# A two-block language-model tower: five engine loops written out, all semaphore targets constants

## The chip, the cores and the metric

The kernel runs on one core of a Trainium2 chip. The metric is device time in microseconds (us): the time of one execution, median over runs. Five engines work side by side and are tied together only by semaphores: PE (TensorE, matmuls), DVE (VectorE), ACT (ScalarE), POOL (GpSimd) and SP (SyncE, which here only starts transfers).

## The reference: what is computed

2 x 1024 token ids become a 2048 x 512 hidden state that passes one layer:

```
h = embed(x)                       # rows of a text table, or codebook rows times a projection
n = layernorm(h); g = n @ W_in.T   # 1024 gates per token
a = exp(-8*sigmoid(g[512:])*softplus(a_param)); b = sqrt(1-a*a)*sigmoid(g[:512])*n
h = h + scan(a, b)                 # h_t = a_t*h_(t-1) + b_t along each sequence
n = layernorm(h); w = top-2 of softmax(n @ G)          # 8 experts
h = h + sum_e w_e*(down_e(silu(gate_e n)*up_e n) + lora_B_e(lora_A_e n))
```

Matmul operands are split into a high and a low part, so each product is three matmuls (lines 281 to 283).

## The kernel before, in words

The 2048 tokens are cut into four blocks of 512 (block 0 to 3), each of four tiles of 128 tokens. Each engine has its own instruction stream, written by hand. Block 0's front part is straight-line code with the loading and splitting of the weights. The middle is a loop of two passes on each of PE, ACT, DVE and POOL (lines 561, 752, 1133, 1289); a pass with index i does the gates and the scan of block i+1, the experts of block i and the embedding of block i+2. The last blocks follow as straight-line code again, with the same helper functions. SP has a loop of 16 passes (line 272), one per output tile: wait until the tile is finished, start its transfer out.

In a loop the number that a semaphore has to reach depends on the pass, so it is computed into a register, and the wait compares with that register. In the trace such a target appears as a register instruction of the engine's queue (POOLq, DVEq, PEldq) ahead of the instruction that waits. Some helpers further carry `register_wait_ends(eng)` (line 245): a semaphore increment of its own that stands between the wait and the instruction that needed it. The helpers are shared, so these increments are also there in the straight-line parts. They stand in `statistics` on DVE (lines 770, 774), in `inverse_std` and `split_latents` on POOL (lines 1203, 1191, 1195) and in `experts` on PE (lines 432, 443).

The steps the prediction speaks of, in the order of one pass:

- `turn_back` (line 343, PE) transposes the scan's result into a bank; `mix_in` (line 793, DVE) adds it to the hidden state; `statistics` takes bn_stats (771) and bn_aggr (775); `inverse_std` (1204, 1207, POOL) makes 1/std; `norm_2` (798, DVE) normalises; `turn_2` (312, PE) transposes; ACT rounds to the high part (580) and `low_2` (805, DVE) takes the low part. PE may not transpose tiles 2 and 3 before the low part of tiles 0 and 1 has been taken, since they share two banks.
- `silu_up` (lines 932, 936, DVE), `weigh` (947, DVE), `high_prod` (652, ACT) and the low part (1230, POOL) prepare one chunk of the experts' product after another; PE's `down` (281 to 283 into `rows`) waits for POOL's part of each chunk.
- `finish` (952, DVE) adds the result, and SP sends the tile out (274).

Of the kernel before, what the change touches and what calls it, by code (L numbers as in the profile page):

```python
# [34 lines left out]
P = 128  # L35
T = 2048
# [22 lines left out]
def tower_program(nc, ids, tok_emb, codebook, proj, w_in, a_param, router, w_ffn,  # L59
                  identity, selector, rank, out):  # L60
    ctx = ExitStack()
    with ctx:
# [68 lines left out]
        ffn_in = [sem(f"ffn_in{n}") for n in range(7)]  # L131
        wait_carrier = sem("wait_carrier")

# [92 lines left out]
        def x1_buffers(b):  # L226


            return (x2_hi, x2_lo) if isinstance(b, int) and b == 0 else (xg_hi, xg_lo)

        def turn_1_bank(b, j):

            return rows[j - 2] if isinstance(b, int) and b == 0 and j >= 2 else turn[j % 2]

# [6 lines left out]
        def gu(w, c, g, k):  # L241
            at = GU + ((2 * c + g) * KC + k) * P
            return w[:, at:at + P]

        def register_wait_ends(eng):


            eng.sem_inc(wait_carrier, 1)

# [4 lines left out]
        def _(sp):  # L254
# [11 lines left out]
            for n in range(FW // PIECE):  # L266
# [4 lines left out]
                sp.dma_start(ffn_stage[n], w_ffn[:, piece(n)]).then_inc(ffn_in[n], 16)  # L271
            with sp.Fori(0, T // P) as t:
                sp.wait_ge(finished, t + 1)
                sp.dma_start(out[t], hidden[:, t, :]).then_inc(stored, 16)
# [4 lines left out]
        def _(pe):  # L279
# [17 lines left out]
            def project(b, j):  # L297

                pe.wait_ge(latent_T_ready, j // 2 + 1 if isinstance(b, int) and b == 0 else b + 2)
# [16 lines left out]
            def turn_1(b, j):  # L316


                if j >= 2 and not (isinstance(b, int) and b == 0):
# [27 lines left out]
            def gate(b, m):  # L347


                x_hi, x_lo = x1_buffers(b)  # L350
                if isinstance(b, int) and b == 0:
                    pe.wait_ge(win_hi_ready, m + 1)
# [4 lines left out]
                if m >= 4:  # L357
                    pe.wait_ge(tanh_done, 2 * KC * b + m - 3)
                elif not (isinstance(b, int) and b == 0):

# [60 lines left out]
            def experts(b, after_gates):  # L421
# [9 lines left out]
                pe.wait_ge(logits_copied, b + 1)  # L431
                register_wait_ends(pe)
                for j in range(TT):
# [8 lines left out]
                pe.wait_ge(routed, ROUTE * (b + 1))  # L442
                register_wait_ends(pe)
                for j in range(TT):
# [115 lines left out]
            pe.wait_ge(select_ready, 1)  # L560
            with pe.Fori(0, NB - 2) as i:
                gates(i + 1, True)
# [14 lines left out]
        def _(act):  # L577
# [22 lines left out]
            def gate_tanh(b, m):  # L600

                if not (isinstance(b, int) and b == 0):
                    act.wait_ge(scanned, KC * (b - 1) + m // 2 + 1)
# [147 lines left out]
            roots(0)  # L751
            with act.Fori(0, NB - 2) as i:
                gates(i + 1, True)
# [11 lines left out]
        def _(dve):  # L765
            def statistics(b, j, stats, moments, added, done):

                for t in (j, j + 1):
                    dve.wait_ge(added, TT * b + t + 1)
                    register_wait_ends(dve)  # L770
                    dve.bn_stats(stats[:, t, :], hidden[:, TT * b + t, :]).then_inc(done, 1)
                for t in (j, j + 1):
                    dve.wait_ge(done, 2 * (TT * b + j) + 1 + t - j)
                    register_wait_ends(dve)
                    dve.bn_aggr(moments[:, t, :], stats[:, t, :]).then_inc(done, 1)  # L775

            def embed(b, j):

                if isinstance(b, int) and b == 0:
                    dve.wait_ge(text_in_0[j // 2], ROWS_IN // 2)  # L780
# [29 lines left out]
            def norm_1(b, j):  # L810
                first = isinstance(b, int) and b == 0
                if first and j in (0, 2):
# [319 lines left out]

            with dve.Fori(0, NB - 2) as i:
                gates(i + 1, True)
# [35 lines left out]
        def _(pool):  # L1170
# [17 lines left out]
            def split_latents(b, slot):  # L1188
                pool.wait_ge(latents_in, ROWS_IN * b)
                pool.wait_ge(latents_turned, b + 1)  # L1190
                register_wait_ends(pool)
                raw = latents[:, slot, :, :]
                pool.tensor_copy(latent_parts[:, :, 0:Q], raw).then_inc(latents_split, 1)
                pool.wait_ge(latents_split, 2 * b + 3)
                register_wait_ends(pool)
                pool.tensor_tensor(latent_parts[:, :, Q:2 * Q], raw,
# [3 lines left out]
            def inverse_std(b, moments, rstd, stats_done, done, count, first=0, last=TT):  # L1200

                pool.wait_ge(stats_done, 2 * (TT * b + last))
                register_wait_ends(pool)
                pool.tensor_scalar(rstd[:, first:last, :], moments[:, first:last, 1:2], EPS, None,  # L1204
# [5 lines left out]
            def whole_x(b, c):  # L1210

                x_hi, x_lo = x1_buffers(b)
                if c == 0:
                    pool.wait_ge(x1_lo_ready, TT * (b + 1))
                    if not (isinstance(b, int) and b == 0):
                        pool.wait_ge(scan_turned, TT * b)
# [71 lines left out]
            pool.memset(route_w[:, :, :].bitcast(F32), 0.0).then_inc(pool_set, 1)  # L1288
            with pool.Fori(0, NB - 2) as i:
                split_latents(i + 2, i)  # L1290
# [56 lines left out]
```

## Time and profile before

| | us |
|---|---|
| median of 3 runs | 342.62 |
| lowest, highest | 342.08, 344.48 |
| the profiled execution: its time | 343.81 |
| the profiled execution: its span | 342.0 |
| PE busy in the span | 304.8 |
| DVE busy | 228.7 |
| ACT busy | 129.7 |
| POOL busy | 125.3 |

The span is what the trace covers, from the first to the last recorded instruction. Times within it count from its start: the loop's two passes lie about at 76 to 152.5 and 152.5 to 229 us. In a timeline a row is start, duration, engine, line and operation; what stands in brackets is how long the engine sat idle before it and what ended that.

### The profile page before, as it was taken

What the parts mean: (1) busy time and instruction counts of PE and PEld (TensorE: products, weight loads), DVE (VectorE), ACT (ScalarE), POOL (GpSimd) and SP (SyncE); (2) the same over time, 40 slices, a digit from 0 to 9 for tenths busy, and PEclk for the clock granted to TensorE, in tenths of its full rate; (3) what the DMA queues carried; (4) which work ended last, traced back from release to release, by engine and by line L of the source; (5) the groups of instructions that cost most, each with busy time, mean ns of one, the idle gap of its engine ahead of it and who ended that gap; (6) DMA issues with size and microseconds to landing.
All of it is one profiled execution on the core that took longest, in us unless ns stands there. A gap on an engine that the chain in (4) does not pass through costs nothing.

```text
span 342.0 us, 4315 instructions
## 1 busy us (share of the span) xinstructions
PE 304.8 (89%) x1446; PEld 247.0 (72%) x1446; DVE 228.7 (67%) x422; ACT 129.7 (38%) x201; POOL 125.3 (37%) x109
## 2 busy tenths in 40 slices
PE   0577974999799999999799999998899998999996
PEld 0356853877578877888578877886688876888884
DVE  5576889697878996306968996348626998344331
ACT  5133953671571822222471732123363621112210
POOL 7788879855700254000700353007000361001230
PEclk9999898799999999999999999999999999999999
DMA  4275510022000001100000001100000001200002
GB/s 112 82 267 169 211 63 1 7 78 79 0 3 0 0 2 52 70 0 0 0 0 0 0 0 61 63 1 0 0 3 0 0 2 46 77 3 0 0 31 92
DMA packets 6591, 13.47 MB, mean 39 GB/s; under 512 B 1738, under 2 KB 2073, under 8 KB 6576
## 3 DMA queue, kind: packets, MB, share of 16 engines
q1 hardware_dynamic: 4352, 10.05, 8.2%
q0 software_dynamic: 1792, 2.91, 3.0%
q10 hardware_dynamic: 432, 0.33, 0.3%
q8 instruction: 8, 0.13, 0.2%
q14 instruction: 7, 0.06, 0.1%
HBM read 10.90 MB, written 4.19 MB: 44 GB/s over the span
## 4 chain that ended last, share of the span: by engine, by line
PE 50%; DVE 19%; issue 14%; POOL 11%; DMA 1%; ACT 1%; POOLq 0%; DVEq 0%
PE ring L281 10%; PE ring L282 10%; PE ring L283 10%; POOL xg_lo L1230 5%; PE rows L281 4%; PE rows L283 4%; PE rows L282 4%; DVE chan L839 3%; PE turn L312 3%; DVE normed L798 3%; DVE chan L856 3%; POOL rstd L1207 2%; POOL hidden L1177 2%; PE turn L343 1%; DVE chan L851 1%
## 5 line engine op out<-in xcount | busy, mean ns | idle before, releaser
L1230 POOL TENSOR_TENSOR xg_lo<-prod,xg_hi 128x512 fp32r<-128x512 f32 x20 | 33.2, 1670 | 84.3 <-ACT xg_hi L652 84.3
L281 PE MATMUL ring<-x_hi,ffn_hi 128*128 128x512 f32 x144 | 56.9, 395 | 0.0
L283 PE MATMUL ring<-x_hi,ffn_lo 128*128 128x512 f32 x144 | 56.3, 391 | 0.0
L282 PE MATMUL ring<-x_lo,ffn_hi 128*128 128x512 f32 x144 | 56.1, 390 | 0.0
L281 PE MATMUL ring<-xg_hi,win_hi 128*128 128x512 f32 (+1 forms) x108 | 41.0, 380 | 0.0
L1204 POOL TENSOR_SCALAR rstd<-moments 128x4 f32<-128x4 f32 (+1 forms) x9 | 2.4, 262 | 104.2 <-DVE moments L775 104.1
L283 PE MATMUL ring<-xg_hi,win_lo 128*128 128x512 f32 (+1 forms) x108 | 39.6, 367 | 0.0
L282 PE MATMUL ring<-xg_lo,win_hi 128*128 128x512 f32 (+1 forms) x108 | 39.6, 366 | 0.0
L281 PE MATMUL rows<-ffn_hi,xg_hi 128*128 128x512 f32 x80 | 32.6, 407 | 1.5 <-POOL xg_lo L1230 1.5
L312 PE MATMUL turn<-ident,normed 128*128 128x128 f32 x120 | 18.9, 289 | 15.7 <-DVE normed L798 7.4
L798 DVE TENSOR_SCALAR normed<-hidden,moments,rstd 128x512 f32<-128x512 f32 (+1 forms) x32 | 26.2, 839 | 9.1 <-POOL rstd L1207 8.7
L282 PE MATMUL rows<-ffn_lo,xg_hi 128*128 128x512 f32 x80 | 31.3, 391 | 0.0
L283 PE MATMUL rows<-ffn_hi,xg_lo 128*128 128x512 f32 x80 | 31.3, 391 | 0.0
L283 PEld LDWEIGHTS ring<-x_hi,ffn_lo 128*128 128x128 f32 x144 | 27.0, 188 | 5.8
L281 PEld LDWEIGHTS ring<-x_hi,ffn_hi 128*128 128x128 f32 x144 | 27.1, 188 | 5.5
L282 PEld LDWEIGHTS ring<-x_lo,ffn_hi 128*128 128x128 f32 x144 | 27.1, 188 | 5.5
L312 PEld LDWEIGHTS turn<-ident,normed 128*128 128x128 f32 x120 | 13.8, 145 | 22.2 <-DVE normed L798 8.7
L952 DVE TENSOR_TENSOR hidden<-hidden,rows 128x512 f32 (+1 forms) x16 | 10.9, 687 | 26.2 <-PE rows L283 26.2
L652 ACT ACTIVATE xg_hi<-prod 128x512 fp32r<-128x512 f32 x20 | 12.5, 632 | 29.8 <-DVE prod L947 29.8
L1177 POOL DMA_INDIRECT latents<-codebook,image_idx x16 | 21.9, 1370 | 4.9 <-issue 4.2
L283 PEld LDWEIGHTS ring<-xg_hi,win_lo 128*128 128x128 f32 x108 | 20.3, 188 | 3.4
L281 PEld LDWEIGHTS ring<-xg_hi,win_hi 128*128 128x128 f32 x108 | 20.4, 189 | 3.2 <-DVE xg_lo L805 0.4
(149 smaller groups left out, 615.7 us busy)
## 6 DMA issues: line engine op xcount, KB each, us to landing
out<-hidden SPq DMA_DIRECT2D x16, 256.0 KB, 2.0
hidden<-w_ffn SPq DMA_DIRECT2D x4, 512.0 KB, 6.0
decay<-w_in SPq DMA_DIRECT2D x2, 512.0 KB, 4.8
mix<-w_in SPq DMA_DIRECT2D x2, 512.0 KB, 6.5
prod<-w_ffn SPq DMA_DIRECT2D x2, 512.0 KB, 3.7
chan<-w_ffn SPq DMA_DIRECT2D x1, 512.0 KB, 3.5
chan<-proj ACTq DMA_DIRECT2D x1, 256.0 KB
latents<-codebook,image_idx POOLq DMA_INDIRECT x16, 2.9
```

Source lines behind the costliest of these rows:

```text
L281: pe.matmul(acc, w_hi, x_hi, start=first, stop=False)
L282: pe.matmul(acc, w_hi, x_lo, start=False, stop=False)
L283: return pe.matmul(acc, w_lo, x_hi, start=False, stop=last)
L312: mm = pe.transpose(bank[:, c * P:(c + 1) * P], normed[:, j % 2, c * P:(c + 1) * P], ident[:, :])
L652: act.activation(xg_hi[:, c, :], prod[:, c % 3, :], ACT.Copy)\
L798: dve.tensor_scalar(normed[:, j % 2, :], hidden[:, TT * b + j, :], moments[:, j, 0:1], rstd[:, j, :], ALU.subtract, ALU.mult)\
L839: dve.scalar_tensor_tensor(chan[:, c, :], mix[:, c, :], 1.0, chan[:, c, :], ALU.add, ALU.mult).then_inc(gated, 1)
L856: dve.tensor_tensor_scan(chan[:, c, :], decay[:, c, :], chan[:, c, :], initial=carry[:, c, :], op0=ALU.mult, op1=ALU.add)\
L952: dve.tensor_tensor(hidden[:, TT * b + j, :], hidden[:, TT * b + j, :], rows[j % 2][:, :], ALU.add).then_inc(finished, 1)
L1177: pool.indirect_dma_start(out=dst(j), out_offset=None, in_=table, in_offset=bass.IndirectOffsetOnAxis(ap=idx[:, t:t + 1], axis=0), bounds_ ...
L1207: pool.tensor_tensor(rstd[:, first:last, :], rstd[:, first:last, :], minus_half[:, first:last, :], ALU.pow).then_inc(done, 1)
L1230: pool.tensor_tensor(xg_lo[:, c, :], prod[:, c % 3, :], xg_hi[:, c, :].bitcast(F32), ALU.subtract)\
```

## The change: what it does

`Fori` becomes Python's `range` on all five engines, so both middle passes (16 on SP) stand in the program one after the other, and every target is a number known when it is built. The registers, the loops' branches, `register_wait_ends` and its semaphore go. The order of the working instructions on each engine is the same; what is computed and every tile and bank stay.

```diff
-        def register_wait_ends(eng):
-            eng.sem_inc(wait_carrier, 1)
...
-            with sp.Fori(0, T // P) as t:
+            for t in range(T // P):
                 sp.wait_ge(finished, t + 1)
                 sp.dma_start(out[t], hidden[:, t, :]).then_inc(stored, 16)
...
                 pe.wait_ge(logits_copied, b + 1)
-                register_wait_ends(pe)
...
-            with pe.Fori(0, NB - 2) as i:
+            for i in range(NB - 2):
                 gates(i + 1, True)
                 router_logits(i, True)
...
-            with act.Fori(0, NB - 2) as i:
+            for i in range(NB - 2):
...
                 for t in (j, j + 1):
                     dve.wait_ge(added, TT * b + t + 1)
-                    register_wait_ends(dve)
                     dve.bn_stats(stats[:, t, :], hidden[:, TT * b + t, :]).then_inc(done, 1)
                 for t in (j, j + 1):
                     dve.wait_ge(done, 2 * (TT * b + j) + 1 + t - j)
-                    register_wait_ends(dve)
                     dve.bn_aggr(moments[:, t, :], stats[:, t, :]).then_inc(done, 1)
...
-            with dve.Fori(0, NB - 2) as i:
+            for i in range(NB - 2):
...
                 pool.wait_ge(stats_done, 2 * (TT * b + last))
-                register_wait_ends(pool)
                 pool.tensor_scalar(rstd[:, first:last, :], moments[:, first:last, 1:2], EPS, None,
                                    ALU.add).then_inc(done, 1)
...
-            with pool.Fori(0, NB - 2) as i:
+            for i in range(NB - 2):
                 split_latents(i + 2, i)
                 gates(i + 1)
                 experts(i, True)
```

POOL in the loop, from 1/std to the whole x; ISA and REGISTER_ALU rows compute targets. Before:

```order
L1202 ISA
L1204 TENSOR_SCALAR rstd<-moments 128x4 [waits stats2_done]
L1206 ISA
L1207 TENSOR_TENSOR rstd<-rstd,minus_half 128x4 [waits rstd2_ready]
L1214 REGISTER_ALU
L1216 ISA [waits x1_lo_ready]
L1217 TENSOR_TENSOR chan<-xg_hi,xg_lo 128x512 [waits scan_turned]
```

And now, for the same stretch of block 1 and the steps behind it:

```order
L1191 TENSOR_SCALAR rstd<-moments 128x4 [waits stats2_done]
L1194 TENSOR_TENSOR rstd<-rstd,minus_half 128x4 [waits rstd2_ready]
L1204 TENSOR_TENSOR chan<-xg_hi,xg_lo 128x512 [waits scan_turned,x1_lo_ready]
L1204 TENSOR_TENSOR chan<-xg_hi,xg_lo 128x512 x3
L1191 TENSOR_SCALAR rstd<-moments 128x4 [waits stats1_done]
```

The four register rows are gone and the working instructions follow each other directly, in the same order.

DVE in the loop, from `statistics` of the embedding through `silu_up` (932, 936) to `weigh` (947). Before:

```order
L775 BN_AGGR moments<-stats 128x2 [waits stats1_done]
L946 ISA [waits up_used]
L947 TENSOR_TENSOR prod<-prod,ring 128x512 [waits spread_done]
L851 TENSOR_TENSOR chan<-chan,mix 128x512 [waits mix_ready]
...
L932 SCALAR_TENSOR_TENSOR prod<-prod,ring 128x512 [waits silu_tanh]
L935 REGISTER_ALU [waits gate_used]
L936 TENSOR_TENSOR prod<-prod,ring 128x512 [waits expert_done]
L946 REGISTER_ALU [waits up_used]
L947 TENSOR_TENSOR prod<-prod,ring 128x512 [waits spread_done]
```

And now:

```order
L765 BN_AGGR moments<-stats 128x2 [waits stats1_done] x2
L937 TENSOR_TENSOR prod<-prod,ring 128x512 [waits spread_done,up_used]
L841 TENSOR_TENSOR chan<-chan,mix 128x512 [waits mix_ready]
...
L922 SCALAR_TENSOR_TENSOR prod<-prod,ring 128x512 [waits silu_tanh]
L926 TENSOR_TENSOR prod<-prod,ring 128x512 [waits expert_done,gate_used]
L937 TENSOR_TENSOR prod<-prod,ring 128x512 [waits spread_done,up_used]
```

Here too only the register instructions leave; a wait that stood on one of them moves to the working instruction behind it. On ACT, one of the two reloads of the tanh table at the start of a pass goes as well, since the second pass follows code that ends with that table in place.

## Rows read from the trace of the kernel before

**Rows 1.** The profile's page: the span, and the chain that ended last, by engine

```profile
span 342.0 us, 4315 instructions
...
PE 50%; DVE 19%; issue 14%; POOL 11%; DMA 1%; ACT 1%; POOLq 0%; DVEq 0%
```

**Rows 2.** Stretches, PE alone: stretch, length, busy (matmuls), granted clock, DMA share, GB/s

```profile
57.80:64.60 6.80, 5.50 (x17) 0.50 0.03 6
```

**Rows 3.** Timeline of PE, second pass of the loop: rows with idle time

```profile
170.55 0.66 PE L312 MATMUL turn<-ident,normed 128*128 128x128 f32 x4 [1.02 <-DVE x_lo L805]
171.60 0.65 PE L312 MATMUL turn<-ident,normed 128*128 128x128 f32 x4 [0.40 <-DVE x_lo L805]
...
208.62 0.50 PE L281 MATMUL rows<-ffn_hi,xg_hi 128*128 128x512 f32 x1 [0.46 <-POOL xg_lo L1230]
```

**Rows 4.** Timeline of PE outside the loop: rows with idle time

```profile
59.10 1.11 PE L312 MATMUL turn<-ident,normed 128*128 128x128 f32 x4 [4.08 <-DVE xg_lo L805]
...
242.43 0.66 PE L312 MATMUL turn<-ident,normed 128*128 128x128 f32 x4 [0.40 <-DVE x_lo L805]
...
287.51 1.06 PE L312 MATMUL turn<-ident,normed 128*128 128x128 f32 x8 [0.97 <-DVE normed L798]
```

**Rows 5.** Timelines of PE, DVE and POOL in the second pass: scan to 1/std

```profile
157.91 1.03 PE L343 MATMUL turn<-ident,chan 128*128 128x128 f32 x8
158.66 1.29 DVE L793 TENSOR_TENSOR hidden<-hidden,turn 128x512 f32 x2 [0.81 <-PE turn L343]
159.86 1.28 DVE L771 BATCH_NORM_STATS2 stats<-hidden 128x6 f32 x2
161.06 0.41 DVE L775 BATCH_NORM_AGGREGATE moments<-stats 128x2 f32<-128x6 f32 x2
161.67 0.23 POOL L1204 TENSOR_SCALAR rstd<-moments 128x4 f32<-128x4 f32 x1 [28.30 <-DVE moments L775]
170.80 0.68 DVE L805 TENSOR_TENSOR x_lo<-turn,x_hi 128x512 fp32r<-128x512 f32 x1
```

**Rows 6.** The same step behind the loop, block 3: timelines of PE and DVE

```profile
228.94 1.03 PE L343 MATMUL turn<-ident,chan 128*128 128x128 f32 x8
229.57 1.28 DVE L793 TENSOR_TENSOR hidden<-hidden,turn 128x512 f32<-128x512 f32 x2 [0.81 <-PE turn L343]
```

**Rows 7.** Timelines of DVE, ACT and POOL: waits without an extra instruction in between

```profile
184.64 0.19 DVE L900 TENSOR_REDUCE route<-route 128x4 f32<-128x32 f32 x1
184.86 0.19 DVE L902 TENSOR_TENSOR route<-route 128x32 f32<-128x32 f32 x1
...
201.36 0.63 ACT L652 ACTIVATE xg_hi<-prod 128x512 fp32r<-128x512 f32 x1 [2.79 <-DVE prod L947]
202.07 2.26 POOL L1230 TENSOR_TENSOR xg_lo<-prod,xg_hi 128x512 fp32r<-128x512 f32 x1 [1.65 <-ACT xg_hi L652]
```

**Rows 8.** Timeline of DVE: `silu_up` in the loop's second pass, and behind the loop

```profile
195.34 0.66 DVE L932 SCALAR_TENSOR_TENSOR prod<-prod,ring 128x512 f32<-128x512 f32 x1
196.13 0.69 DVE L936 TENSOR_TENSOR prod<-prod,ring 128x512 f32<-128x512 f32 x1
...
269.81 0.67 DVE L932 SCALAR_TENSOR_TENSOR prod<-prod,ring 128x512 f32<-128x512 f32 x1
270.51 0.69 DVE L936 TENSOR_TENSOR prod<-prod,ring 128x512 f32<-128x512 f32 x1
```

**Rows 9.** Timelines of DVE and of SP's queue at the end

```profile
338.72 0.69 DVE L952 TENSOR_TENSOR hidden<-hidden,rows 128x512 f32<-128x512 f32 x1 [2.71 <-PE rows L283]
339.61 0.34 SPq L274 DMA_DIRECT2D out<-hidden  x1
```

**Rows 10.** The page's DMA queues: packets, MB, share of 16 engines' span

```profile
q8 instruction: 8, 0.13, 0.2%
```

**Rows 11.** Timeline of PE across the branch back to the loop's start

```profile
142.55 0.60 PE L312 MATMUL turn<-ident,normed 128*128 128x128 f32 x4
142.90 0.37 PE L281 MATMUL ring<-xg_hi,win_hi 128*128 128x256 f32 x1
```

More of the change, by code:

```diff
@@ L131, in tower_program @@
         ffn_in = [sem(f"ffn_in{n}") for n in range(7)]
-        wait_carrier = sem("wait_carrier")
         latents_in, text_in = sem("latents_in"), sem("text_in")
@@ L226, in x1_buffers @@
         def x1_buffers(b):
-            return (x2_hi, x2_lo) if isinstance(b, int) and b == 0 else (xg_hi, xg_lo)
+            return (x2_hi, x2_lo) if b == 0 else (xg_hi, xg_lo)
         def turn_1_bank(b, j):
-            return rows[j - 2] if isinstance(b, int) and b == 0 and j >= 2 else turn[j % 2]
+            return rows[j - 2] if b == 0 and j >= 2 else turn[j % 2]
         def win_raw(m):
@@ L297, in project @@
             def project(b, j):
-                pe.wait_ge(latent_T_ready, j // 2 + 1 if isinstance(b, int) and b == 0 else b + 2)
+                pe.wait_ge(latent_T_ready, j // 2 + 1 if b == 0 else b + 2)
                 for t in (j, j + 1):
@@ L316, in turn_1 @@
             def turn_1(b, j):
-                if j >= 2 and not (isinstance(b, int) and b == 0):
+                if j >= 2 and not (b == 0):
                     pe.wait_ge(x1_lo_ready, TT * b + j - 1)
@@ L350, in gate @@
                 x_hi, x_lo = x1_buffers(b)
-                if isinstance(b, int) and b == 0:
+                if b == 0:
                     pe.wait_ge(win_hi_ready, m + 1)
@@ L358, in gate @@
                     pe.wait_ge(tanh_done, 2 * KC * b + m - 3)
-                elif not (isinstance(b, int) and b == 0):
+                elif not (b == 0):
                     pe.wait_ge(tanh_done, 2 * KC * (b - 1) + m + 5)
@@ L442, in experts @@
                 pe.wait_ge(routed, ROUTE * (b + 1))
-                register_wait_ends(pe)
                 for j in range(TT):
@@ L600, in gate_tanh @@
             def gate_tanh(b, m):
-                if not (isinstance(b, int) and b == 0):
+                if not (b == 0):
                     act.wait_ge(scanned, KC * (b - 1) + m // 2 + 1)
@@ L773, in statistics @@
                     dve.wait_ge(done, 2 * (TT * b + j) + 1 + t - j)
-                    register_wait_ends(dve)
                     dve.bn_aggr(moments[:, t, :], stats[:, t, :]).then_inc(done, 1)
             def embed(b, j):
-                if isinstance(b, int) and b == 0:
+                if b == 0:
                     dve.wait_ge(text_in_0[j // 2], ROWS_IN // 2)
@@ L810, in norm_1 @@
             def norm_1(b, j):
-                first = isinstance(b, int) and b == 0
+                first = b == 0
                 if first and j in (0, 2):
@@ L1194, in split_latents @@
                 pool.wait_ge(latents_split, 2 * b + 3)
-                register_wait_ends(pool)
                 pool.tensor_tensor(latent_parts[:, :, Q:2 * Q], raw,
@@ L1202, in inverse_std @@
                 pool.wait_ge(stats_done, 2 * (TT * b + last))
-                register_wait_ends(pool)
                 pool.tensor_scalar(rstd[:, first:last, :], moments[:, first:last, 1:2], EPS, None,
@@ L1214, in whole_x @@
                     pool.wait_ge(x1_lo_ready, TT * (b + 1))
-                    if not (isinstance(b, int) and b == 0):
+                    if not (b == 0):
                         pool.wait_ge(scan_turned, TT * b)
```

## The prediction, made before the result was known

> **What bounds the kernel now.** I read the page first. Half of the chain that ended last is PE, a fifth DVE, a ninth POOL [rows 1]: PE sets the pace, and where it stops, a DVE step or a POOL step let it go on. So an instruction that this change removes is worth something only where it delays one of PE's restarts, or the end. I then read PE's timeline for such restarts. In a pass of the loop they stand at two places. In the first (the transposes of the normalised tiles) PE waits for DVE, for 1.02 and 0.40 us in the rows shown [rows 3]. In the second (the down projection) it waits for POOL's low part, 0.46 us in the row shown [rows 3]. The first kind also stands behind the loop, at 242.43 and 287.51 us, and ahead of it, at 59.10 us [rows 4]. Everything else in a pass is matmuls at an unbroken pitch.
>
> The trace holds a natural comparison: block 3's gates run the same helpers as straight-line code with constant targets. A step that takes the same time there as in the loop has nothing to gain from constants. The `register_wait_ends` increments stand in both, so for them I need another row.
>
> **Part by part.** The times are of the profiled execution.
>
> *A: the increment ahead of bn_aggr and of 1/std.* In the loop the second bn_stats ends at 159.86 + 1.28 = 161.14, the pair of bn_aggr at 161.06 + 0.41 = 161.47, and POOL starts 1/std at 161.67, 0.20 later [rows 5]. A DVE instruction that waits for its own predecessor with the wait on itself starts 184.86 - (184.64 + 0.19) = 0.03 after its end, and POOL with the wait on itself starts 202.07 - (201.36 + 0.63) = 0.08 after the releaser's end [rows 7]. So without the increments the second bn_aggr could start at 161.17 and, at the 0.19 of such a small step, end at 161.36: 0.11 earlier. POOL then starts 0.08 behind it instead of 0.20: another 0.12. DVE does nothing in between but wait for POOL, so the 0.23 goes on through `norm_2` and the low parts to PE. It lies on PE's path in passes 1 and 2 and in block 3's gates (3 x 0.23). Twice both halves of the tiles run back to back on a busy DVE, so that the first half's 0.11 counts too: in the statistics of block 1 whose chain ends at 59.10, and in block 3's before 287.51 [rows 4] (2 x 0.34). Sum 1.37. Bounds: 0, if DVE's and POOL's slow stretches behind it (they run at the same time there) take the time back; 1.37 + 0.11 x 3, if the first half counts everywhere.
>
> *B: PE's turned scan to DVE's add, in the loop.* From the start of the eight transposes to the first add it is 158.66 - 157.91 = 0.75 [rows 5], as straight-line code 229.57 - 228.94 = 0.63 [rows 6]. It is ahead of A on the same path: 0.12 in each pass, 0.24. Bounds 0 and 0.24.
>
> *C: DVE's low part to PE's transpose, in the loop.* 171.60 - (170.80 + 0.68) = 0.12 [rows 3, 5]; direct waits take 0.03 to 0.08 [rows 7], so 0.04 to 0.09; I take 0.07 twice, 0.14.
>
> PE can take A, B and C together, 0.42 a pass, since its waits there are longer than that, 1.02 and then 0.40 behind an already shortened one [rows 3].
>
> *D: `silu_up`.* Its second step starts 196.13 - 195.34 = 0.79 after the first in the loop and 270.51 - 269.81 = 0.70 behind it [rows 8]. Two of them lie in DVE's unbroken run before the wait at 208.62, whose 0.46 can take their 0.18 [rows 3]. Twice: 0.36. Bounds 0 and 0.46 x 2 = 0.92.
>
> *E: the end.* SP starts the last transfer 339.61 - (338.72 + 0.69) = 0.20 after DVE [rows 9]; with the wait on the transfer itself I take the 0.08 of rows 7. 0.12, on the path. Bounds 0 and 0.17 (a pick-up of 0.03).
>
> *At nothing:* the register instructions of the routing steps, of ACT and of most of PE run while their engine executes the instruction before, and the same steps take the same time behind the loop. The reload of the tanh table that goes away lies in front of an ACT that waits for PE anyway. Where PE no longer waits for DVE, PE's own matmuls are next, and nothing is late.
>
> *The branches and the code.* PE's four transposes at the end of a pass start at 142.55 and the next pass's first matmul at 142.90 [rows 11], 0.09 per transpose: the branch back costs PE nothing that can be seen. I take 0. The Trainium skill ("Runtime: NRT & Kernel Launch", section "Instruction fetch mechanics") says that a taken branch out of the buffered code has to fetch its target first and stalls, and that straight-line code streams; by that the sum would be larger by one fetch. It is the second rival below, and the row on the branch speaks against it.
>
> **Sum:** 1.37 + 0.24 + 0.14 + 0.36 + 0.12 = 2.23 us. Against the profiled execution (343.81 us: 342.0 of span [rows 1] and 1.8 around it) that gives 341.6. The median of the runs shown, 342.62, is 1.2 below that execution; the gain is in waits that every execution has, so I set it against the median: 340.4 us, 0.65% less.
>
> **Rivals.**
>
> *1. The written-out code stalls on its own fetching, and the kernel gets slower.* The second pass's code now comes from memory a second time. The page counts 8 fetches of 16 KB, in all 0.2% of 16 x 342 us = 10.9 us, or 1.4 each [rows 10]. They serve all of the program, in which the loop's body stands once; a pass is 76.5 of the 342 us, so the second pass makes 8 x 76.5 / 265.5 = 2.3, at most 3 more. If PE stood still for each: +4.2, with the sum 342.6 - 2.2 + 4.2 = 344.6; without the sum 346.8. It decides from stalls of 2.2 us on. Against it: eight such fetches happen now, and no restart of PE is without a DVE or POOL step that explains it. 0.08.
>
> *2. The branches do stall an engine that PE waits for,* and one fetch of 1.4 us goes: 339.0. The pitch across PE's branch speaks against it. What the Trainium skill says of branches, above, speaks for it. 0.05.
>
> *3. The slow clock ahead of the loop goes.* From 57.8 to 64.6 PE has half its clock, 1.2 GHz [rows 2], in and after the idle stretch of 4.08 us that ends at 59.10 [rows 4]. PE's work from 59.1 to 64.6 would take half as long at 2.4 GHz, 2.75 us less: 337.6. A shortens that idle stretch by 0.34 only. 0.1.
>
> *4. Nearly nothing arrives.* The waits are taken up by DVE and POOL slowing each other, or the compiled waits keep an instruction of their own; E and a part of B remain: 342.4. The rows of the program now show no such instruction, and behind the loop the same steps are faster. 0.17.
>
> **How the numbers follow.** My sum has 0.6. The four rivals have 0.08, 0.05, 0.1 and 0.17. About 1% (3.4 us) is what a measurement of this kernel can tell from no change; so faster means below 339.2, slower above 346.0. Below 339.2 lie rival 3, half of rival 2, and some 0.06 of the sum's own scatter (the three runs lie 2.4 us apart): 0.19. Above 346.0 lies part of rival 1, 0.03. The rest, 0.78, is within 1%. The range reaches from 338.6 (the sum with its upper bounds, 2.23 + 0.33 + 0.56 + 0.05 = 3.2, and scatter) to 343.0 (nothing gained, and scatter); rival 3 and most of rival 1 are left out, with 0.2.
>
> **What would show it.** A: POOL's 1/std starts about 0.08 behind bn_aggr, in both middle blocks and in block 3. B and C: 0.63 and about 0.05 in the middle blocks too. D: 0.70 between the steps of `silu_up`, and PE's wait for POOL in the down projection down from 0.46 to about 0.3. E: the last transfer starts under 0.1 behind DVE. The two middle blocks together shorter by some 1.2 us. Wrong: a restart of PE in a middle block with no releaser but issue (rival 1), or DVE steps beside POOL that last longer by what A gave (rival 4).

## The result, and the profile after

| | before | after |
|---|---|---|
| median of 14 runs each, us | 344.04 | 340.29 |
| lowest, highest | 342.08, 345.45 | 340.12, 342.18 |
| the profiled execution: time, span | 343.81, 342.0 | 340.19, 338.4 |

The ratio is 0.9913, with a 95% interval of 0.9892 to 0.9934: between 0.66 and 1.08% less time, clear of no change, though inside the 1% or so in which the prediction put most of its chance. The forecast of 340.4 us lies 0.1 from the measured median, but that flatters the working. The gain between the two medians is 3.75 us and my sum was 2.23; the two meet only because I set the sum against a median of three runs, 342.62, and 14 runs of the same kernel have 344.04. Where the other 1.5 us come from is most of what follows.

The page of the changed kernel, answering [rows 1] and [rows 10]: span, chain by engine, the instruction queue's packets, MB and share.

```profile
span 338.4 us, 3903 instructions
...
q8 instruction: 11, 0.18, 0.2%
...
PE 51%; DVE 27%; issue 9%; POOL 7%; DMA 2%; ACT 2%; POOLq 0%; DVEq 0%
```

412 instructions are gone, and "issue", the part of the chain for which the profile shows no reason, fell from 14% to 9%. The code is longer: 11 fetches instead of 8.

Timelines of PE, DVE and POOL in the second middle block, answering [rows 3] and [rows 5] (start, duration, engine, line; in brackets the idle time before and what ended it).

```profile
155.42 1.03 PE L337 MATMUL turn<-ident,chan 128*128 128x128 f32 x8
156.06 1.28 DVE L783 TENSOR_TENSOR hidden<-hidden,turn 128x512 f32<-128x512 f32 x2 [0.93 <-PE turn L337]
157.26 1.28 DVE L762 BATCH_NORM_STATS2 stats<-hidden 128x6 f32<-128x512 f32 x2
158.46 0.30 DVE L765 BATCH_NORM_AGGREGATE moments<-stats 128x2 f32<-128x6 f32 x2
158.84 0.23 POOL L1191 TENSOR_SCALAR rstd<-moments 128x4 f32<-128x4 f32 x1 [28.06 <-DVE moments L765]
...
166.94 0.68 DVE L795 TENSOR_TENSOR x_lo<-turn,x_hi 128x512 fp32r<-128x512 f32 x1
167.68 0.66 PE L306 MATMUL turn<-ident,normed 128*128 128x128 f32 x4 [1.00 <-DVE x_lo L795]
168.73 0.66 PE L306 MATMUL turn<-ident,normed 128*128 128x128 f32 x4 [0.40 <-DVE x_lo L795]
```

From the end of bn_stats (157.26 + 1.28 = 158.54) to POOL's 1/std it is 158.84 - 158.54 = 0.30 us; before it was 161.67 - 161.14 = 0.53. That is A, 0.23. From the scan's transposes to the add it is 0.64 instead of 0.75 (B). PE takes up the low part 167.68 - 167.62 = 0.06 after its end instead of 0.12 (C).

DVE's `silu_up` in the second pass, PE's waits in the down projections of both passes, PE's wait ahead of the last experts, and the end, answering [rows 8], [rows 3], [rows 4] and [rows 9].

```profile
125.43 0.50 PE L275 MATMUL rows<-ffn_hi,xg_hi 128*128 128x512 f32 x1 [0.16 <-POOL xg_lo L1217]
...
192.57 0.66 DVE L922 SCALAR_TENSOR_TENSOR prod<-prod,ring 128x512 f32<-128x512 f32 x1
193.27 0.69 DVE L926 TENSOR_TENSOR prod<-prod,ring 128x512 f32<-128x512 f32 x1
...
205.68 0.50 PE L275 MATMUL rows<-ffn_hi,xg_hi 128*128 128x512 f32 x1 [0.46 <-POOL xg_lo L1217]
...
284.00 1.06 PE L306 MATMUL turn<-ident,normed 128*128 128x128 f32 x8 [0.67 <-DVE normed L788]
...
335.26 0.69 DVE L942 TENSOR_TENSOR hidden<-hidden,rows 128x512 f32<-128x512 f32 x1 [2.71 <-PE rows L277]
335.98 0.33 SPq L268 DMA_DIRECT2D out<-hidden  x1
```

The steps of `silu_up` stand 0.70 apart instead of 0.79. The wait of 0.46 that I named for D is still 0.46; the wait that shrank is an earlier one of the same projection, which had 0.27 before and is not among my rows. For A and B too the wait that shrank is one that my rows leave out, the first of PE's waits in the second pass: 0.79 before and 0.47 after, while the waits of 1.02 and 0.40 that I named stay at 1.00 and 0.40. Two rows of before, then one of the changed kernel:

```profile
166.13 0.63 PE L312 MATMUL turn<-ident,normed 128*128 128x128 f32 x4 [0.79 <-DVE normed L798]
...
204.38 0.50 PE L281 MATMUL rows<-ffn_hi,xg_hi 128*128 128x512 f32 x1 [0.27 <-POOL xg_lo L1230]
```

```profile
163.31 0.63 PE L306 MATMUL turn<-ident,normed 128*128 128x128 f32 x4 [0.47 <-DVE normed L788]
```

PE's wait ahead of the last experts went from 0.97 to 0.67. SP starts the last transfer 0.03 behind DVE instead of 0.20.

So every step is there, D alone at less than its size. Against the first profile, though, PE reaches the first `turn_back` of the middle blocks at 75.74 instead of 77.67 us, 1.93 earlier, where A had 0.34 to give. From there to the last transfer it took 261.94 before (77.67 to 339.61) and takes 260.24 now (75.74 to 335.98): 1.70 less, of a forecast of 1.89 for that stretch. The surplus lies ahead of the middle blocks. I use these two numbers, the **point of `turn_back`** and the **stretch** behind it, for all runs below.

### The profile page after: what moved, and what is told of

Same layout as the page of the kernel before. It is cut to its first block, busy times and chain, and to the rows that moved or that the text cites. A ratio compares the mean times of both kernels' runs of the same rounds, so it can differ in the third digit from the quotient of the medians.

```text
span 338.4 us, 3903 instructions
## 1 busy us (share of the span) xinstructions
PE 303.7 (90%) x1446; PEld 246.2 (73%) x1446; DVE 228.1 (67%) x422; ACT 128.5 (38%) x200; POOL 125.6 (37%) x109
## 4 chain that ended last, share of the span: by engine, by line
PE 51%; DVE 27%; issue 9%; POOL 7%; DMA 2%; ACT 2%; POOLq 0%; DVEq 0%
PE ring L275 10%; PE ring L277 10%; PE ring L276 10%; DVE chan L846 5%; PE rows L275 4%; PE rows L276 4%; PE rows L277 4%; DVE chan L829 3%; DVE chan L841 3%; DVE normed L788 3%; PE turn L306 3%; DVE stats L762 2%; POOL rstd L1194 2%; DVE prod L937 2%; DVE hidden L783 2%
## 5 line engine op out<-in xcount | busy, mean ns | idle before, releaser
L788 DVE TENSOR_SCALAR normed<-hidden,moments,rstd 128x512 f32<-128x512 f32 x32 | 26.3, 840 | 8.8 <-POOL rstd L1194 8.5
L942 DVE TENSOR_TENSOR hidden<-hidden,rows 128x512 f32<-128x512 f32 x16 | 10.9, 686 | 26.3 <-PE rows L277 26.3
L783 DVE TENSOR_TENSOR hidden<-hidden,turn 128x512 f32<-128x512 f32 x16 | 10.2, 680 | 18.7 <-PE turn L337 18.7
```

Of the source, the lines that this page charges most:

```text
L783: dve.tensor_tensor(hidden[:, TT * b + t, :], hidden[:, TT * b + t, :], turn[(t + 1) % 2][:, :], ALU.add).then_inc(mixed, 1)
L788: dve.tensor_scalar(normed[:, j % 2, :], hidden[:, TT * b + j, :], moments[:, j, 0:1], rstd[:, j, :], ALU.subtract, ALU.mult)\
L942: dve.tensor_tensor(hidden[:, TT * b + j, :], hidden[:, TT * b + j, :], rows[j % 2][:, :], ALU.add).then_inc(finished, 1)
```

## The experiments

**Theory:** the stretch shrinks by the terms of the sum and nothing else, and the surplus ahead of it is where PE's half-clock stretches fall, which the change doesn't decide. **Rivals:** the written-out code itself is worth more than the terms (branches, fetching, queues); or it costs something and the terms are larger.

### Increments and loops apart (e1, e2)

e1 keeps all loops, and leaves the increments out wherever the block is a plain number:

```diff
...
-            eng.sem_inc(wait_carrier, 1)
+            if not isinstance(b, int):
+                eng.sem_inc(wait_carrier, 1)
```

> The kernel before with its loops, but with the semaphore increments of register_wait_ends left out wherever the block is a plain number (ahead of the loop and behind it). Theory A (the increment delays bn_aggr and 1/std by 0.23 where it stands on PE's path): from the first transpose of the scan (77.67 us before) to the start of the last transfer it was 261.94 us; here it is shorter by 0.23 in block 3's gates and 0.34 before the last transposes, so 261.4; POOL's 1/std starts 0.08 behind bn_aggr in block 3 and 0.20 behind it in the loop. Rival (all of the gain is the loop's: branches, registers): 261.9, and the 0.20 costs nothing. Ahead of the loop 0.34 less, if the clock falls as before.

e2 is the written-out kernel with the increments of DVE and of POOL's 1/std put back (the one ahead of bn_stats is not shown here):

```diff
...
                     dve.wait_ge(done, 2 * (TT * b + j) + 1 + t - j)
+                    register_wait_ends(dve)
                     dve.bn_aggr(moments[:, t, :], stats[:, t, :]).then_inc(done, 1)
...
                 pool.wait_ge(stats_done, 2 * (TT * b + last))
+                register_wait_ends(pool)
```

> The changed kernel, written out, with the increments put back on DVE and POOL's 1/std (a wait, an increment, then the instruction). Theory A: the stretch from the first transpose of the scan to the last transfer, 261.94 before and 260.24 in the changed kernel, is 261.2 here, as 3 x 0.23 + 0.34 = 1.0 comes back; B, C, D and E stay gained. Rival (the gain is that of the written-out loops, the increments are free): 260.2.

| | median (runs), us | ratio to before, 95% | turn_back | stretch |
|---|---|---|---|---|
| e1 | 342.86 (12) | 0.9980, 0.9959 to 1.0001 | 75.90 | 261.34 |
| e2 | 342.55 (12) | 0.9967, 0.9943 to 0.9992 | 77.55 | 261.20 |

(before on that chip: 343.88, 33 runs.) Both stretches are within 0.1 of the theory's. The medians are not needed for that: e1's alone can't be told from no change. e2, DVE and POOL in the second middle block:

```profile
160.55 0.41 DVE L771 BATCH_NORM_AGGREGATE moments<-stats 128x2 f32<-128x6 f32 x2
161.16 0.23 POOL L1198 TENSOR_SCALAR rstd<-moments 128x4 f32<-128x4 f32 x1 [28.27 <-DVE moments L771]
```

With the increment back, POOL is again 161.16 - 160.96 = 0.20 behind, in straight-line code with constant targets. So A is the increment and not the loop. In e2 the stretch is 0.96 longer than in the changed kernel; A's part of it was 1.03.

### One engine's loop at a time (e6, e7)

e6 keeps the loop on PE alone, e7 on DVE alone; increments stand only there. The loops of ACT, POOL and SP were not tried by themselves. Against the changed kernel:

```diff
-            for i in range(NB - 2):
+            with pe.Fori(0, NB - 2) as i:
```

```diff
-            for i in range(NB - 2):
+            with dve.Fori(0, NB - 2) as i:
```

> The changed kernel with the loop and the register targets kept on PE alone (two increments in a pass with it). Theory C: PE picks up DVE's low part 0.07 later in each pass, so the stretch from the first transpose of the scan to the last transfer is 260.24 + 0.14 = 260.4. Rival on branches (a taken branch makes PE fetch): 1.4 more, 261.6. Rival on written-out code (fetching the second pass's code cost PE something, which this loop saves): less than 260.2.

> The changed kernel with the loop, the register targets and, in its two passes, the increments kept on DVE alone. Theory: B (0.12), D (0.18) and DVE's half of A (0.11) come back in each pass, so the stretch from the first transpose of the scan to the last transfer is 260.24 + 0.82 = 261.1; the two steps of silu_up 0.79 apart again in the passes. Rival (DVE's register targets are hidden, PE's matter): 260.2.

e6: 341.76 us (8 runs), 0.9947 (0.9925 to 0.9969), turn_back 76.41, stretch 260.27. e7: 341.78 us (10 runs), 0.9945 (0.9925 to 0.9965), turn_back 76.95, stretch 260.75 (before: 343.86, 17 runs). PE of e6 across its branch back, and DVE and PE at C's place:

```profile
140.78 0.60 PE L313 MATMUL turn<-ident,normed 128*128 128x128 f32 x4
141.14 0.37 PE L282 MATMUL ring<-xg_hi,win_hi 128*128 128x256 f32 x1
...
167.67 0.68 DVE L806 TENSOR_TENSOR x_lo<-turn,x_hi 128x512 fp32r<-128x512 f32 x1
168.48 0.65 PE L313 MATMUL turn<-ident,normed 128*128 128x128 f32 x4 [1.07 <-DVE x_lo L806]
```

The branch takes no time to be seen: 0.36 from the four transposes to the next matmul, and 0.35 in the changed kernel (140.07 to 140.42), where no branch stands between them. C is there again, 168.48 - 168.35 = 0.13, and PE falls behind the changed kernel by 0.07 and 0.06 at the two places; some of that is made up by the end, so that the whole loop on PE costs 0.03 to 0.13. The Trainium skill ("Runtime: NRT & Kernel Launch", section "Instruction fetch mechanics") says that a taken branch whose target is out of the buffered code stalls for a fetch. No such stall is seen here: one of the 1.4 us that rival 2 reckoned with would have stood in the stretch, which is 260.27 with PE's loop and 260.24 without. Whether the target was out of the buffered code no run shows, so this doesn't test the sentence itself.

e7, `silu_up` in the second pass:

```profile
194.17 0.66 DVE L933 SCALAR_TENSOR_TENSOR prod<-prod,ring 128x512 f32<-128x512 f32 x1
194.96 0.69 DVE L937 TENSOR_TENSOR prod<-prod,ring 128x512 f32<-128x512 f32 x1
```

0.79 is back, with B's 0.74, and DVE's own half of A. PE loses 0.20 in each pass up to its transposes (B and A's 0.11: 0.23) and 0.10 and 0.06 in the down projections (D: 0.18 each was forecast). The stretch grows by 0.51 to 260.75, where 261.1 was expected: by this run D is worth a third to a half of what I gave it.

### The same two kernels again (e5, e10)

> The changed kernel once more, beside the next three, for a second execution with its trace. Clock theory: from the first transpose of the scan to the last transfer it takes 260.2 again (within 0.1), while the half-clock stretches ahead of the loop may fall at other places (before: 33.9 to 37.3 and 57.8 to 64.6; changed: 50.7 to 54.1 and 57.5 to 60.9) and the first transpose moves with them by up to 2 us; median 340.1 to 341.3, against 343.9 for the kernel before 3 to 3.8 less. Rival (the 1.6 us gained ahead of the loop are the changed code's own): the first transpose stays at 75.7 in every execution.

> The kernel before, unchanged, profiled a second time. Theory (the surplus of the result over the sum lies ahead of the first pass, in where PE's stretches at clock 0.50 fall, which differs from execution to execution of one and the same kernel): the stretch from the first transposes of the second-pass loop to the last transfer is 261.7 to 262.2 again, as in the first profile (261.94), while the point at which it begins moves by 0.5 to 2.5 us from 77.67 if the stretches at 0.50 fall elsewhere, and stays within 0.2 us of it if they fall at the same places. Rival (the surplus is the written-out code's own, so the kernel before always begins that stretch at the same time): 77.5 to 77.9 wherever the clock falls.

Windows over PE alone (stretch, length, busy, granted clock, DMA share, GB/s), of the kernel before in its first profile:

```profile
33.87:37.28 3.41, 3.41 (x11) 0.50 1.03 423
...
50.68:54.09 3.41, 2.66 (x15) 1.00 0.00 0
```

With [rows 2] these are its two falls to 1.2 GHz ahead of the middle blocks: at 33.87, and from 57.8 to 64.6. The same of the kernel before, second profile (e10):

```profile
33.87:37.28 3.41, 3.38 (x17) 1.00 1.03 422
51.12:54.53 3.41, 3.41 (x11) 0.50 0.00 0
57.94:61.35 3.41, 3.26 (x12) 0.50 0.04 7
```

Of the changed kernel, first profile:

```profile
50.68:54.09 3.41, 3.41 (x11) 0.50 0.00 0
57.51:60.92 3.41, 3.12 (x11) 0.50 0.03 7
33.87:37.28 3.41, 3.38 (x17) 1.00 1.03 418
```

And of the changed kernel, second profile (e5, whose 6 runs have a median of 341.25, ratio 0.9925, 0.9898 to 0.9952):

```profile
58.30:65.13 6.83, 5.77 (x17) 0.50 0.03 6
```

e5 has its other fall at 34.41. So each kernel was caught with each of these two patterns, and the point of `turn_back` goes with the pattern and not with the kernel:

| | clock 0.50 from | turn_back | stretch | time, us |
|---|---|---|---|---|
| before, first | 33.87 and 57.77 (6.8 us) | 77.67 | 261.94 | 343.81 |
| changed, second (e5) | 34.41 and 58.30 (6.8 us) | 78.06 | 260.15 | 342.43 |
| before, second (e10) | 51.12 and 57.94 (3.4 us) | 76.04 | 261.88 | 342.33 |
| changed, first | 50.68 and 57.51 (3.4 us) | 75.74 | 260.24 | 340.19 |

One and the same kernel before differs by 1.63 at that point and by 1.48 in its time; the stretch behind it is the same to 0.06. The 1.63 can be followed row by row. PE at both ends of the falls, in the first profile and then in e10:

```profile
33.74 1.04 PE L293 MATMUL turn<-ident,latent_parts 128*128 128x128 f32 x4 [2.01 <-DVE latent_parts L1028]
...
64.77 0.39 PE L281 MATMUL ring<-x_hi,win_hi 128*128 128x512 f32 x1
```

```profile
33.75 0.66 PE L293 MATMUL turn<-ident,latent_parts 128*128 128x128 f32 x4 [1.84 <-DVE latent_parts L1028]
...
62.73 0.39 PE L281 MATMUL ring<-x_hi,win_hi 128*128 128x512 f32 x1
```

At 33.74 the two agree to 0.01. The fall at 33.87 puts the first profile 1.31 behind, and a wait of PE for DVE leaves 1.01 of that. In e10's fall at 51.12 e10 loses 1.57, but PE's wait for DVE that ends at 59.10 [rows 4] takes that up: the first profile is 1.01 behind again. The second half of the long fall, at 1.2 GHz where e10 has 2.4, adds 1.03: 64.77 - 62.73 = 2.04. Of that 0.41 goes back on DVE, whose last clamp ahead of the scan lasts longer in e10, 1.18 against 0.43 us; the next section comes to it.

The other profiles fall in with it best when `turn_back` is counted from PE's first transposes, those of the first latents (9.18 to 9.83 us in these profiles, so that 0.6 us of the differences lies there). With falls at 33 to 34 and, the long one, from 57 to 58 on (before, e2, e5) it is 68.30 to 68.32 behind them; with a fall at 50 to 51 and none or the short one behind it (changed and e10; e1 and e6, which have another at 23) 66.48 to 66.70; with falls at 34 and 51 (e7) 67.77, whichever loops and increments the kernel has.

The last two rows of the table have one pattern, and there the change is worth 342.33 - 340.19 = 2.14 us, of which 0.2 lies outside the spans (340.3 and 338.4). The first two rows differ by 1.38 only: e5's first transposes come at 9.76 instead of 9.35, which takes 0.4 of the 1.79 that its stretch is shorter.

The medians of the result hide this: 9 of the changed kernel's 14 runs lie at 340.1 to 340.7 and 5 at 341.3 to 342.2, while of the kernel before 4 lie at 342.1 to 342.7 and 10 at 343.6 to 345.5. Its median is one of the later group, the other's one of the earlier. That these groups are the two patterns is in part borne out by each run's span and the mean of PE's granted clock in it (1.000 is 2.4 GHz), which are on record for the changed kernel's 14 runs and e5's 6, and for 70 runs of the kernel before that stand beside the experiments. Where the mean clock is 0.988 or more, the spans' medians are 338.4 (8 runs) and 340.9 (30); where it is 0.985 or less, 339.5 (12) and 341.95 (40). So a lower mean clock goes with 1.1 us, and at either level the spans of the two kernels lie about 2.5 apart (on different occasions). But it doesn't sort the groups cleanly: three of the 9 earlier runs have 0.983 to 0.985, one of the 5 later ones 0.990.

A second part of the surplus lies where no trace reaches. Time less span is 1.76 to 1.85 us in the changed kernel's 20 runs, and 1.76 to 2.93 in the 70 of the kernel before, 0.3 more in the mean. e3 and e12 below keep all loops and have 1.76 to 1.86, so the loops alone don't make it; what does stays open. How large it was in the kernel before's 14 runs of the result isn't on record.

### Holding PE busy through its waits (e3, e4, e9, e12)

If the pattern is the surplus, both kernels with PE kept from idling ahead of the middle blocks must differ by the sum alone. e3 is the kernel before and e4 the changed one, each with 56 more transposes whose results nobody reads (`keep_warm(n)` is n of them; the wait ahead of the ten keeps them off a bank that ACT still reads):

```diff
+            keep_warm(16)
             turn_latents(1)
...
+            pe.wait_ge(tanh_done, 4)
+            keep_warm(10)
             turn_1(1, 0)
...
+            keep_warm(30)
             turn_1(1, 2)
```

> The kernel before, with idle transposes (16, 10 and 30) that fill three waits of PE ahead of the loop, so that the stretches at half clock there go. Clock theory (what the changed kernel gained beyond the sum, some 1.5 us, is where PE's half clock fell ahead of the loop): PE keeps its full clock from 33 to 65 us, the first transpose of the scan comes at 74.5 to 75.5 instead of 77.67, the median falls from 344.0 to 341 to 342. Rival (the clock there lies beside other work): the time stays within 0.5 of 344.0.

> The changed kernel with the same idle transposes as in the run before this one. Clock theory: with the clock out of the way the changed kernel is ahead of the kernel before by the sum alone, 2.2 us (e3 minus e4 between 1.8 and 2.6), and its time is 338.5 to 339.5. Rival (the excess belongs to the written-out code itself): e3 minus e4 is 3.5 or more.

e3: 344.29 us (12 runs), 0.9989 (0.9967 to 1.0010), turn_back 76.61. e4: 342.27 us (10 runs), 0.9937 (0.9916 to 0.9959), turn_back 76.45. Their difference, 2.02, is what the theory wanted, and not by luck of the groups: e3's runs lie at 342.7 to 343.0 (5) and 344.3 to 344.8 (7), e4's at 340.7 to 341.0 (3) and 341.8 to 342.4 (7), so that earlier and later runs alike are 2.0 apart. The mean clock is 0.993 to 1.000 in the earlier runs and 0.989 to 0.995 in the later, to which both profiles belong. The times missed the theory: neither kernel gained by the fillers. e4, timelines of DVE and POOL ahead of the first scan, and PE's wait for it:

```profile
64.46 2.22 DVE L839 TENSOR_SCALAR mix<-mix 128x512 f32<-128x512 f32 x1 [0.76 <-ACT mix L608]
64.57 1.82 POOL L1274 MEMSET hidden<- 128x2048 f32 x1
67.06 1.76 DVE L1080 MEMSET hidden<- 128x2048 f32 x1 [0.37 <-issue]
68.75 0.62 DVE L845 TENSOR_TENSOR chan<-chan,mix 128x512 f32<-128x512 f32 x1
76.45 1.37 PE L337 MATMUL turn<-ident,chan 128*128 128x128 f32 x8 [2.45 <-DVE chan L850]
```

e4, window over PE behind that wait:

```profile
77.00:81.00 4.00, 4.00 (x14) 0.57 0.34 95
```

PE is early now and waits 2.45 us for the scan, and in these profiles its clock falls there instead, to a mean of 0.57 over four microseconds of matmuls. The idling alone doesn't decide that: e1, e6 and e7 wait 2.41 to 2.44 us at the same place, and their clock stays at 1.00 behind it. The scan is late because DVE's last clamp lasted 2.22 us beside POOL's zeroing, where the clamps before it took 0.41, and because DVE's own zeroing of 1.76 stands between it and the scan. The clamp begins 0.11 ahead of POOL's zeroing and ends at 64.46 + 2.22 = 66.68, 0.28 behind its end, which makes up nearly all of the usual 0.41: beside the zeroing it stands still. In all ten profiles in which the two meet it ends 0.28 behind the zeroing, whenever it began (lasting 2.18 in e1, 1.26 in the changed kernel, 1.18 in e10, 0.92 in e9). DVE's own zeroing is not held up like that: partly beside POOL's it takes its 1.76 (e8, e9). So e8 moves that zeroing ahead of the clamp in the changed kernel, e9 does it with the fillers of e4, and e12 is the kernel before with both edits:

```diff
-            clamp(0, 3)
-
             dve.wait_ge(ffn_lo_pool, FW // PIECE - FFN_DVE)
             dve.memset(hidden[:, 3 * TT:4 * TT, :], 0.0).then_inc(zeroed, 1)
+            clamp(0, 3)
```

> The changed kernel with DVE's zeroing of the last block's hidden rows one step earlier, ahead of the last clamp instead of behind it. In the changed kernel the last clamp before the loop took 1.26 us instead of 0.43, beside POOL's own zeroing, and DVE's zeroing (1.76) then held the scan's first product until 68.03, 0.6 behind the square root it needs. Theory (given back there): the first transpose of the scan comes 0.5 to 0.9 earlier than in e5, 0.2% of the time: 339.4 to 339.8. Rival (the zeroing only meets POOL's zeroing earlier, and the last clamp and its square root are late instead): same time as e5.

> The written-out kernel with the fillers of e4 on PE and with VectorE's zeroing of the last block's accumulator put ahead of its last clamp. In e4 the last clamp ahead of the first scan step took longer than 0.43 us and the zeroing stood between it and the scan, and the first transposes of the second pass began at 76.45 us. Theory (the zeroing and the stretched clamp held the first scan step back by some 1.5 us in e4): they begin at 74.7 to 75.3, the stretch from there to the last transfer stays near 260.2 plus what PE loses where its clock falls inside it, and the time is 340.5 to 341.3. Rival (the scan waits on the square root anyway, as in the run of e8): 76.2 to 76.6 and 342.0 to 342.5.

> The kernel before with the two edits of e9 (the fillers on PE, and VectorE's zeroing ahead of its last clamp), so that e9 and this one differ by the change alone, with no stretch at clock 0.50 between prologue and end. Theory (the change is worth the waits of its five terms, of which the first pass's part of the increments is covered here by GpSimd's queue): 1.5 to 2.3 above e9, 341.6 to 342.5 if e9 stays at 340.14. Rival (the 3.75 us between the medians is what the written-out code is worth): 343.6 to 344.2.

| | median (runs), us | lowest, highest | ratio to before, 95% | turn_back |
|---|---|---|---|---|
| e8 | 340.88 (6) | 340.12, 341.51 | 0.9910, 0.9884 to 0.9936 | 77.06 |
| e9 | 340.14 (4) | 340.03, 340.23 | 0.9913, 0.9883 to 0.9943 | 74.26 |
| e12 | 341.77 (10) | 341.61, 341.98 | 0.9956, 0.9934 to 0.9979 | 74.78 |

(before: 343.86 with e8, 343.26 with e9, 342.74 with e12.) e8 missed its forecast of 339.4 to 339.8 and is not to be told from the changed kernel: its profile has the long fall, 56.99 to 63.82, so that its clamp took 0.43, as in e5 too, and DVE then waited 2.31 us for ACT's square root. e9 came out better than its theory, 0.4 us earlier at `turn_back` and in its time. e9 and e12 have no fall at all between prologue and end, as windows over PE show; e9 first, then e12:

```profile
21.00:337.00 316.00, 299.17 (x1476) 1.00 0.10 34
```

```profile
21.00:339.00 318.00, 299.27 (x1476) 1.00 0.10 34
```

And with the falls the scatter is gone: 0.2 and 0.4 us between lowest and highest, where the kernel before has 3, its part outside the span included. The change is worth 341.77 - 340.14 = 1.63 here, and 1.94 between the last transfers of the two profiles (337.76 and 335.82). That is in the theory's 1.5 to 2.3; the rival that written-out code is worth 3.75 had 343.6 and more for e12. (e9 and e12 ran on different chips, beside medians of before of 343.26 and 342.74, so the 1.63 carries what chips differ by.)

### What stands behind it (e11)

e9 gained 1.5 us at `turn_back` over the first profile of the changed kernel, and gave 1.3 of it back 8 us later. e9, PE, then POOL:

```profile
82.90 0.63 PE L287 MATMUL turn<-ident,latent_parts 128*128 128x128 f32 x4 [1.15 <-POOL latent_parts L1188]
```

```profile
76.16 1.00 POOL L1171 DMA_INDIRECT hidden<-tok_emb,text_idx  x1 [3.05 <-DMA hidden<-tok_emb,text_idx]
...
80.07 1.00 POOL L1171 DMA_INDIRECT hidden<-tok_emb,text_idx  x1 [0.30 <-issue]
81.06 0.54 POOL L1279 MEMSET route_w<- 128x512 f32 x1
81.54 0.41 POOL L1186 CAST latent_parts<-latents 128x256 fp32r<-128x256 f32 x1
82.03 0.72 POOL L1188 TENSOR_TENSOR latent_parts<-latents,latent_parts 128x256 fp32r<-128x256 f32 x1
82.73 0.23 POOL L1195 TENSOR_SCALAR rstd<-moments 128x4 f32<-128x4 f32 x1
```

POOL's split of the latents stands behind its text gathers, and 1/std behind the split. e11 puts the split ahead of the last gathers, where POOL waits for earlier ones:

```diff
+            split_latents(2, 0)
             pool.wait_ge(zeroed, 4 + NB * BT // SEQ)
             gather_text(3)
...
-                split_latents(i + 2, i)
+                if i > 0:
+                    split_latents(i + 2, i)
```

> The kernel of e9 with GpSimd's split of the second middle block's latents put ahead of its last text gathers, into its wait of 3.05 us for earlier gathers. In e9 PE's matmuls ran at full clock from the prologue to the end, but PE waited 1.15 us at 82.90 us for that split, and VectorE's 1/std stood behind the split in GpSimd's queue until 82.73 us. Theory (GpSimd's queue is the floor under e9): the transposes of the split latents start at 81.5 to 81.7 us, 1/std at 81.3 to 81.5, and the time is 338.6 to 339.2. Rival (another wait of the first pass, VectorE's normalisation, takes the place of this one): 339.6 to 340.2.

339.09 us (4 runs, 339.03 to 339.13), 0.9880 (0.9837 to 0.9922) of before's 342.74. PE and POOL of e11:

```profile
81.77 0.60 PE L287 MATMUL turn<-ident,latent_parts 128*128 128x128 f32 x4
```

```profile
74.67 0.72 POOL L1188 TENSOR_TENSOR latent_parts<-latents,latent_parts 128x256 fp32r<-128x256 f32 x1
...
81.78 0.25 POOL L1195 TENSOR_SCALAR rstd<-moments 128x4 f32<-128x4 f32 x1
```

PE doesn't wait there any more, and the kernel is 1.05 below e9 (0.94 between the last transfers of the profiles; again on another chip), the fastest version of all. 1/std came at 81.78, not at 81.3 to 81.5 as I wrote: POOL's zeroing of `route_w` still stands ahead of it.

## Why the prediction was right, and where it wasn't

The ladder of the sum can be read from the two profiles with one clock pattern (e10 and the changed kernel): by how much each PE row is earlier, taken at the rows where that number steps.

| step | term | forecast | measured |
|---|---|---|---|
| first `turn_back` | A, prologue | 0.34 | 0.30 |
| pass 1, transposes of tiles 0 and 1 | A + B | 0.35 | 0.31 |
| pass 1, tiles 2 and 3 | C | 0.07 | 0.07 |
| pass 1, down projection | D | 0.18 | 0.13 |
| pass 2, the same three places | A + B, C, D | 0.35, 0.07, 0.18 | 0.32, 0.07, 0.05 |
| block 3's gates | A | 0.23 | 0.21 |
| ahead of the last experts | A, both halves | 0.34 | 0.36 |
| last transfer | E | 0.12 | 0.12 |
| sum | | 2.23 | 1.94 |

- **A, B, C and E were right in their mechanism and nearly in size.** e2 shows A by itself, e6 C, e7 B together with DVE's half of A; E rests on the rows at the end alone. Two readings were off. The waits of 1.02 and 0.40 were not the ones to take A and B: an earlier one of 0.79 did, which I had left out. And of the prologue's 0.30 in the table, 0.08 stands there from PE's first transposes on (9.34 and 9.26 us), ahead of any of these steps, so A's part is 0.22 of the forecast 0.34 and the sum 1.86.
- **D was mis-sized, and put at the wrong wait.** I read that PE's wait of 0.46 could take DVE's 0.18. The wait that took it is the first of the projection, 0.27 before and 0.16 after in pass 1. Ahead of the two `silu_up`, though, DVE had gained less on e10 than PE: 0.63 against 0.68 in pass 1, 1.07 against 1.20 in pass 2. The 0.18 first made up for that, and PE got the rest, 0.13 and 0.05. The wait of 0.46 is untouched. I saw one of two waits and took the larger.
- **Branches and code at nothing:** right. PE's loop kept costs 0.03 to 0.13 including C (e6), DVE's no more than its terms (e7), and the ladder leaves nothing over for the loops that were not tried alone. The fetches went from 8 to 11, as many as rival 1 had reckoned at most, and in the middle blocks no restart of PE lacks a releaser from DVE or POOL.
- **The step that failed is the one to the median.** I argued that the gain is "in waits that every execution has" and took 2.23 off a median of three. The gain is; the base is not. The kernel before has executions some 1.5 us apart by their clock pattern, and on later occasions up to 1.2 us apart in what lies outside the span, and three runs don't say which the median of more will be. So 340.4 came within 0.1 by luck: base and gain were each about 1.5 us too small, the base by 344.04 - 342.62 and the gain by 3.75 - 2.23.
- **Rival 3** had the right place and the wrong cause. The half-clock stretch at 57.8 to 64.6 was half as long in the profile after, but it was so in the kernel before too, the second time. The change didn't send it away. And taking the falls away paid only once DVE's zeroing and POOL's split were out of the way too: e4 gained nothing by it, e9 little, and e11 lies 1.2 us below the changed kernel's median (e9 and e11 ran on other chips).
- **Rival 4** is not seen in the middle blocks. Ahead of them it is, in small: in the changed kernel's first profile the last clamp lasted 1.26 us instead of 0.41 beside POOL's zeroing, and took back part of what the clock gave. That is the pattern's and not the change's: e10, the kernel before, has 1.18 there, and the profiles with the long fall have 0.43 in both kernels.

Left open: why the falls come at one place in one execution and at another in the next, and what the kernel before spends outside its span.

## What to carry to other kernels

A semaphore increment or a register target between a wait and its instruction cost 0.06 to 0.17 us here where it stood in a chain that PE, or the end, waited for; the ladder leaves nothing for all the others. So count the chains, not the instructions, and ask whether the engine in the chain is as early as the one that waits. Before a sum of small terms is set against a median, look whether the runs lie in groups and what of their time lies outside the span, and compare executions with the same clock pattern, from a point behind which both are alike. An engine freed earlier buys only what the next late one allows: here the scan behind a zeroing, then a split behind gathers.

## What the hardware showed that I had not expected

- The falls of PE's clock, and not the code, make most of the scatter of this kernel: 2.1 us between the runs of the changed kernel with them, 0.2 to 0.4 without (e9, e12). In the kernel before up to 1.2 us outside the span comes on top (2.93 against 1.76). e11 has one early fall, at 21.8 us, and still lies within 0.1.
- Fillers moved the fall before they removed it: in the profiles of e3 and e4 it came in PE's matmuls behind the next wait, of 2.45 us. In e1, e6 and e7 the same wait of 2.4 us brought no fall.
- DVE's clamp of 128x512, 0.41 us alone, took 0.92 (e9), 1.26 (changed) and 2.22 us (e3, e4) where POOL's 1.8 us memset ran beside it, and ended 0.28 us behind that memset each time: it stood still beside it. A DVE memset, partly beside the same POOL memset, took no longer than without.
- A DMA issue with the wait on itself came 0.03 us behind its releaser, as fast as a DVE instruction behind DVE.
